# Spreading expert gates over the partitions: matmuls against a diagonal instead of a round trip through HBM

## The chip, the cores and the metric

The kernel runs on one core of a Trainium2 chip. The metric is the device time of one execution in microseconds (us). In the timed runs of the kernel before, the median of three is 327.13 us.

## The reference

Two blocks follow each other. The first adds a fake-quantised product of the layer-normed input with a context. The second is a mixture of experts with a shared expert:

```python
x = x + tanh(g_xattn[0]) * fake_quant(layernorm(x)) @ fake_quant(ctx)
t = layernorm(x).reshape(-1, 1024)                     # 1024 tokens, width 1024
scores = softmax(t @ router_w + router_b) + router_bias
gate = top2_of_16_experts(scores)                      # (tokens, 16), zero where not chosen
for e in range(16):
    h = silu(t @ ew1[e] + eb1[e]) * (t @ ew2[e] + eb2[e])        # width 256
    y += gate[:, e, None] * (h @ ew3[e] + eb3[e])
z = silu(t @ sw1 + sb1) * (t @ sw2 + sb2) @ sw3 + sb3            # shared expert, width 512
x = x + tanh(g_ffn[0]) * (y + z)
```

The kernel runs only experts that some token chose. The first two of these have written-out code (slots 0 and 1); more are handled in a loop under a condition. With the data of this case exactly two experts are chosen, so the loop never runs.

## The kernel before

The 1024 tokens are 8 tiles of 128 rows (`NT`), 4 of them (`TB`) in each of two halves of 512 tokens (`B`). The five engines have a hand-written program each, and semaphores tie them together. Every f32 operand of a matmul is split into a high and a low f16 part, so each product takes three matmuls. The order is set by how each engine's code is written; there is no scheduler.

The part that the change touches runs like this.

- TensorE (PE) computes the second half of the shared expert's up projection, `shared_up(1, c, w)`, c = 0 to 3, w = 0 and 1, 24 matmuls each (L1155). In the meantime VectorE (DVE) does the routing, and `list_experts` writes the list of chosen experts `EL` and their count `nexp`.
- DVE's `gate_column` then gives the gates of slots 0 and 1 in `gate`: a token is a partition there. The experts' hidden units need them the other way round: `GR[:, j, b, :]` is 512 gates in a row, the same on every partition, since in `SA` a hidden unit is a partition and a token is a column.
- Before, that turn is a chain: one transpose on PE (L1287), a copy from PSUM to `gateT` on DVE (L849), a write to a tensor `gate_dram` in HBM (L338), and a read that broadcasts it to 128 partitions (L342). The two transfers are issued by SyncE (SP). `g_in` tells that they have landed.
- The two experts follow in 8 units `expert_up(u)` of 48 matmuls (L1312). Of each, ScalarE (ACT) does the silu (L593), GpSimd (POOL) multiplies by the gates (L428), DVE adds the bias and multiplies the two halves (L867, signals `eu_hf`), ACT makes the high part (L599) and DVE the low part (L873).
- `finish_rows(i)` on DVE (L885 to L887, three operations on 128x1024) adds the residual terms of tile i. It stands behind certain units: one tile each behind units 0 to 3, two (tiles 4 and 5) behind unit 4, one each behind 5 and 6.
- Each engine reads the count of experts (`chosen`, L240), and branches over the loop of further experts. Then `tile_down(i)` computes the down projections of the 8 tiles on PE (L1369, 24 matmuls for tiles 0 to 3, 48 for 4 to 7), DVE adds each to `X` (L896), and SP writes the result out.

PE's wait for all of the units' hidden values before the loop of further experts stands inside the condition:

```python
n = chosen(pe)
with pe.If(n > SLOTS):
    pe.wait_ge(eu_hf, 8)
    with pe.Fori(SLOTS, n) as a:
```

Of the kernel before, what the change touches and what calls it, by code (L numbers as in the profile page):

```python
# [5 lines left out]
ALU = mybir.AluOpType  # L6
# [3 lines left out]
P = 128  # L10
# [14 lines left out]
XLINKS = 3 + NT  # L25
# [7 lines left out]
DNS = HS * WS  # L33
EPS = 1e-5
# [3 lines left out]
def build(nc, x, ctx_in, g_xattn, g_ffn, x1_scale, x1_zp, x2_scale, x2_zp, router_w, router_b, router_bias,  # L38
          ew1, eb1, ew2, eb2, ew3, eb3, sw1, sb1, sw2, sb2, sw3, sb3, out):
    x_t = x.rearrange("b (t p) d -> (b t) p d", p=P)  # L40
    gate_dram = nc.dram_tensor("gate_dram", [SLOTS * NT, P], F32, kind="Internal").ap()
# [3 lines left out]
    with es:  # L45
# [79 lines left out]
        gateT = sb("gateT", [SLOTS * NT, P], F32)  # L125
# [30 lines left out]
        GR = view(areaQ, 1024, 2048, F32, "p (j b t) -> p j b t", j=SLOTS, b=B)  # L156
        HE = [a[:, :, :].rearrange("p a n -> p (a n)").bitcast(F16).rearrange("p (h q t) -> p h q t", h=2, q=2 * HC)
# [37 lines left out]
        gate_rdy, gate_T, gateT_rdy, gd_out, g_in = sem("gate_rdy"), sem("gate_T"), sem("gateT_rdy"), sem("gd_out"), sem("g_in")  # L195
# [9 lines left out]
        xb_in, xg_rdy, xg_T, xgT_rdy = sem("xb_in"), sem("xg_rdy"), sem("xg_T"), sem("xgT_rdy")  # L205
        xgd_out, xg_in = sem("xgd_out"), sem("xg_in")
# [37 lines left out]
        def _(sp):  # L244
# [105 lines left out]

            with sp.If(n > SLOTS):
                sp.wait_ge(w3_lo, 2 * SLOTS)
                sp.wait_ge(rows_fin, NT)
                sp.wait_ge(eu_hf, 8)
                with sp.Fori(SLOTS, n) as a:
# [7 lines left out]
                    sp.wait_ge(xgT_rdy, a - 1)  # L363
                    sp.sem_inc(further, 1)
                    sp.dma_start(gate_dram[0:NT, :], gateT[0:NT, :]).then_inc(xgd_out, 16)
                    sp.wait_ge(xgd_out, 16 * a - 16)
                    sp.sem_inc(further, 1)
                    sp.dma_start(GR[:, 0, :, :].rearrange("p b t -> p (b t)"),
                                 gate_dram[0:NT, :].rearrange("(o r) p -> o (r p)", o=1).to_broadcast([P, NT * P]))\
                        .then_inc(xg_in, 16)  # L370
                    for q in range(4):
                        load_up_quarter(e, q, xw_in[q])
# [1031 lines left out]
```

## Time and profile before

| | |
|---|---|
| median of 3 runs | 327.13 us (326.59 to 327.14) |
| the profiled execution, its own time | 326.59 us |
| its span, first to last instruction | 324.7 us |
| outside the span | 1.9 us |
| PE busy | 299.0 us, 92% |
| DVE busy | 186.0 us, 57% |
| ACT busy | 104.7 us, 32% |
| POOL busy | 25.7 us, 8% |

All stretches are given from the start of the span. In the profile's tables an operation stands with its line, its engine, output and inputs, and its shape. What is in square brackets behind a row is how long its engine had been idle before, and who released it. A busy time of a matmul includes its latency, so neighbouring ones overlap: a 128x512 matmul shows 379 ns, and the step from one to the next is read from the count of matmuls in a stretch.

### The profile page before, as it was taken

Reading aid. Unit: us, or ns where it says so; the run is one execution under the profiler, and the core shown is the slowest. Engines: PE = TensorE matmul, PEld = TensorE weight load, DVE = VectorE, ACT = ScalarE, POOL = GpSimd, SP = SyncE. Lnnn points to the kernel's source line nnn. Section 1 sums busy time; section 2 is a strip of 40 time slices with the busy share of each in tenths; the row PEclk is TensorE's granted clock in tenths of the full one; section 3 lists DMA queues with packets and bytes.
Section 4 is the critical chain, followed back from the end, with each engine's and each line's share of the span. In section 5 each row is a group of like instructions: output and inputs, shape, how many; then the busy total and the mean of one; then the engine's idle time right before and its main releaser. Section 6 shows DMA issues by size and latency. Waiting matters only on the chain.

```text
span 324.7 us, 4586 instructions
## 1 busy us (share of the span) xinstructions
PE 299.0 (92%) x1892; PEld 151.5 (47%) x1892; DVE 186.0 (57%) x330; ACT 104.7 (32%) x113; POOL 25.7 (8%) x33
## 2 busy tenths in 40 slices
PE   0369879989999999999999999999999999999995
PEld 0234379964444444644444444444444344444442
DVE  2876897785698863585362565378674542110111
ACT  2888266868682450110343301313111000000000
POOL 2100120110000310000000011110121100000000
PEclk9999999999999999999999999999999999999999
DMA  7999044239960455000697600000000011300111
GB/s 285 415 314 290 1 131 131 63 96 230 308 215 0 91 105 129 2 2 0 182 342 256 219 40 2 0 0 0 2 0 0 4 67 67 129 28 36 67 65 65
DMA packets 34163, 35.55 MB, mean 109 GB/s; under 512 B 16068, under 2 KB 28380, under 8 KB 34012
## 3 DMA queue, kind: packets, MB, share of 16 engines
q1 hardware_dynamic: 34128, 35.23, 34.6%
q8 instruction: 16, 0.26, 0.3%
q14 instruction: 7, 0.06, 0.1%
q10 hardware_dynamic: 12, 0.00, 0.0%
HBM read 27.88 MB, written 4.20 MB: 99 GB/s over the span
## 4 chain that ended last, share of the span: by engine, by line
PE 80%; DVE 8%; SPq 7%; ACT 1%; DMA 1%; issue 1%; POOL 1%; DVEq 0%
PE PS L1312 26%; PE PS L1155 19%; PE PS L1369 19%; PE PS L1190 6%; PE PS L1102 6%; SPq L256 4%; DVE stats L662 2%; DVE areaW L716 2%; PE PS L1109 1%; DMA sbr<-in_L_ffn_sb_dram 1%; SPq L248 1%; DVE X L733 1%; PE PS L1171 1%; DVE wrow L742 1%; PE PS L1197 1%
## 5 line engine op out<-in xcount | busy, mean ns | idle before, releaser
L1155 PE MATMUL PS<-areaT,areaW 128*128 128x512 f16 x288 | 62.6, 379 | 1.4 <-DVE SA L747 1.4
L1155 PEld LDWEIGHTS PS<-areaT,areaW 128*128 128x128 f16 x288 | 28.0, 98 | 34.8 <-DVE SA L747 1.6
L1312 PE MATMUL PS<-areaT,area 128*128 128x512 f16 x192 | 41.6, 379 | 0.0
L1312 PE MATMUL PS<-areaT,areaW 128*128 128x512 f16 x192 | 41.6, 379 | 0.0
L896 DVE SCALAR_TENSOR_TENSOR X<-PS,cf,X 128x512 f32<-128x512 f32 x16 | 12.0, 751 | 47.6 <-PE PS L1369 47.1
L1102 PE MATMUL PS<-area,areaQ 128*128 128x512 f16 x128 | 30.5, 389 | 0.9 <-DVE area L699 0.5
L1312 PEld LDWEIGHTS PS<-areaT,area 128*128 128x128 f16 x192 | 18.8, 98 | 22.7
L1312 PEld LDWEIGHTS PS<-areaT,areaW 128*128 128x128 f16 x192 | 18.8, 98 | 22.7
L662 DVE BATCH_NORM_STATS2 stats<-X 128x6 f32<-128x512 f32 x32 | 20.5, 682 | 4.4 <-DMA X<-in_x_dram 4.2
L1369 PE MATMUL PS<-SW,areaH 128*128 128x512 f16 x96 | 22.0, 379 | 0.0
L1369 PE MATMUL PS<-areaW,QI 128*128 128x512 f16 x96 | 22.0, 379 | 0.0
L1369 PE MATMUL PS<-areaW,rows 128*128 128x512 f16 x96 | 20.9, 379 | 0.8 <-issue 0.8
L410 POOL TENSOR_TENSOR lnR<-lnV,mhalf 128x1 f32<-128x1 f32 (+1 forms) x13 | 13.5, 1035 | 100.8 <-DVE lnV L665 100.8
L428 POOL TENSOR_TENSOR SA<-SA,areaQ 128x512 f32<-128x512 f32 x8 | 10.7, 1342 | 132.8 <-ACT SA L593 132.8
L867 DVE SCALAR_TENSOR_TENSOR SA<-PS,ebu,SA 128x512 f32<-128x512 f32 x8 | 6.0, 751 | 26.3 <-POOL SA L428 26.3
L593 ACT ACTIVATE SA<-PS,ebc 128x512 f32<-128x512 f32 x8 | 5.5, 687 | 47.8 <-PE PS L1312 47.8
L1190 PE MATMUL PS<-SW,areaH 128*128 128x512 f16 x96 | 20.9, 379 | 0.0
L1102 PEld LDWEIGHTS PS<-area,areaQ 128*128 128x128 f16 x128 | 12.3, 100 | 16.0 <-DVE area L699 1.7
L489 ACT ACTIVATE rows<-X,lnB,lnA 128x1024 f32<-128x1024 f32 x8 | 9.9, 1240 | 20.4 <-DVE lnB L673 20.4
L1171 PE MATMUL PS<-areaT,areaW 128*128 128x128 f16 x256 | 14.9, 219 | 1.2 <-issue 1.2
L1369 PEld LDWEIGHTS PS<-areaW,rows 128*128 128x128 f16 x96 | 9.3, 97 | 12.4 <-issue 1.2
L1171 PEld LDWEIGHTS PS<-areaT,areaW 128*128 128x128 f16 x256 | 14.4, 98 | 1.3 <-issue 1.3
(154 smaller groups left out, 335.8 us busy)
## 6 DMA issues: line engine op xcount, KB each, us to landing
ring<-in_L_ffn_sw_dram SPq DMA_DIRECT2D x12, 512.0 KB, 4.7
X<-in_x_dram SPq DMA_DIRECT2D x8, 512.0 KB, 6.1
areaT<-in_ctx_dram SPq DMA_DIRECT2D x8, 512.0 KB, 10.8
ring<-in_ctx_dram SPq DMA_DIRECT2D x8, 512.0 KB, 4.2
ring<-in_L_ffn_ew_dram SPq DMA_DIRECT2D x16, 256.0 KB, 5.6
out_dram<-X SPq DMA_DIRECT2D x7, 512.0 KB, 2.6
ring<-in_L_ffn_ew_dram SPq DMA_DIRECT2D x2, 1024.0 KB, 5.0
areaQ<-gate_dram SPq DMA_DIRECT2D x1, 1024.0 KB, 5.4
```

The costliest lines, as they stand in the source:

```text
L256: sp.dma_start(ring[:, r % 4, :].rearrange("p (k n) -> p k n", k=KC), w.rearrange("(k p) n -> p k n", p=P)[:, :, (k // 2) * P:(k // 2 + 1) ...
L410: nc.gpsimd.tensor_tensor(lnR[:, lo:lo + n], lnV[:, lo:lo + n], mhalf[:, 0:n], ALU.pow)\
L428: nc.gpsimd.tensor_tensor(SA[:, u % 2, :], SA[:, u % 2, :], GR[:, j, b, :], ALU.mult).then_inc(eu_gated, 1)
L489: nc.scalar.activation(rows[:, i % 2, :], X[:, i, :], ACT.Identity, bias=lnB[:, i:i + 1], scale=lnA[:, i:i + 1]).then_inc(ln_xs, 1)
L662: ins = v.bn_stats(stats[:, i, 6 * h:6 * h + 6], X[:, i, h * 512:(h + 1) * 512])
L896: v.scalar_tensor_tensor(X[:, i, hs], PS[:, pb + h, :], cf[:, 11:12], X[:, i, hs], ALU.mult, ALU.add)\
L1102: mm(PS[:, AT_BANK[i] + h, :], Q1T[:, i % TB, k, :], Q2[:, k, h * 512:(h + 1) * 512], start=(k == 0), stop=False)
L1155: last = mm(PS[:, SU_BANK[half * SC + c] + w, lo:hi], SW[:, wp, 2 * c + w, k, :], XT[:, xp, k, tk], start=(k == 0 and n == 0), stop=(k == ...
L1171: mm(PS[:, 4 + 2 * c + w, tk], SW[:, 0, 2 * c + w, k, :], XT[:, xp, k, tk], start=(k == 0 and xp == 0), stop=False)
L1190: last = mm(PS[:, pb + h, :], HT[:, hp, c, i * P:(i + 1) * P], SW3[:, wp, c, hs], start=(c == 0 and n == 0), stop=(c == SC - 1 and n == 2))
L1312: last = mm(PS[:, EU_BANK[u] + w, :], W12S[j][:, wp, k, cs], XT[:, xp, k, b * S:(b + 1) * S], start=(k == 0 and n == 0), stop=(k == KC - 1 ...
L1369: last = mm(PS[:, DN_BANK[i] + h, :], ht[:, hp, q, ts], w3[:, wp, c, hs], start=(s == 0 and m == 0), stop=(s == len(parts) - 1 and m == 2))
```

## The change

The gates are now spread by PE. `split_gates` on DVE scales them by 16 and splits them into a high and a low f16 part, `gsp`. POOL multiplies the identity matrix `idh` by them, so that each 128x512 piece of `DG` holds four diagonal matrices side by side with the gates of four tiles; there are eight pieces (2 slots, 2 parts, 2 halves). PE multiplies each by a matrix of ones: every output row is then the gates themselves. The results go to the PSUM banks 0 to 3, and ACT copies them to `GR` with a scale of 1/16. The transpose, the copy to `gateT` and both transfers are gone. `DG` lies in `QI`, which is free at that time.

The eight matmuls stand between `shared_up(1, 2, 1)` and `shared_up(1, 3, 0)`, and wait for all eight pieces. ACT's four copies stand behind the silu and the high part of the shared expert's third chunk. POOL's `gate_unit` waits for these copies in place of `g_in`.

Three more things move. `finish_rows` no longer stands behind the units 2 and 3; tiles 2 and 3 are behind unit 4, 4 and 5 behind unit 5, 6 and 7 behind unit 6. On PE, SP and ACT the waits that stood just inside the condition for further experts now stand ahead of it. And the loop of further experts, which doesn't run here, gets its gates in the same new way.

```diff
@@ SP
             load_bias_columns(e1, 1, eb_in[1])
-            sp.wait_ge(gateT_rdy, 1)
-            sp.dma_start(gate_dram[:, :], gateT[:, :]).then_inc(gd_out, 16)
             for j, e in enumerate((e0, e1)):
                 load_row(e, j, b3_in)
-            sp.wait_ge(gd_out, 16)
-            sp.dma_start(GR.rearrange("p j b t -> p (j b t)"),
-                         gate_dram.rearrange("(o r) p -> o (r p)", o=1).to_broadcast([P, SLOTS * NT * P])).then_inc(g_in, 16)
...
+            sp.wait_ge(w3_lo, 2 * SLOTS)
+            sp.wait_ge(rows_fin, NT)
+            sp.wait_ge(eu_hf, 8)
             with sp.If(n > SLOTS):
-                sp.wait_ge(w3_lo, 2 * SLOTS)
-                sp.wait_ge(rows_fin, NT)
-                sp.wait_ge(eu_hf, 8)
@@ POOL
+            pool.wait_ge(gate_rdy, 1)
+            pool.wait_ge(at_done, NT)
+            for j in range(SLOTS):
+                for h in range(2):
+                    for b in range(B):
+                        nc.gpsimd.tensor_tensor(DG[:, j, h, b, :, :], idh[:, :].unsqueeze(1).to_broadcast([P, TB, P]),
+                                                gsp[:, h, j, b * TB:(b + 1) * TB].unsqueeze(2).to_broadcast([P, TB, P]),
+                                                ALU.mult).then_inc(dg_rdy, 1)
+
             def gate_unit(u):
 
                 j, b = u // 4, u // 2 % 2
-                pool.wait_ge(g_in, 16)
+                pool.wait_ge(g_rdy, 2 * j + b + 1)
@@ ACT
+            def gate_rows(idx, done, count, dst, got):
+
+                act.wait_ge(done, count)
+                nc.scalar.activation(dst, PS[:, idx, :], ACT.Copy, scale=1.0 / GS).then_inc(got, 1)
+
...
             su_silu_of(SC + 2)
             su_hi_of(SC + 2)
+            for idx in range(2 * SLOTS):
+                gate_rows(idx, g_done, idx + 1, GR[:, idx // B, idx % B, :], g_rdy)
...
             n = chosen(act)
+            act.wait_ge(eu_done, 8)
             with act.If(n > SLOTS):
-                act.wait_ge(eu_done, 8)
@@ DVE
-            def turned_gates(n, count_T, signal):
-
-                dve.wait_ge(*count_T)
-                v.tensor_copy(gateT[0:n, :], PS[0:n, 1, P:2 * P]).then_inc(signal, 1)
+            def split_gates(sl, link=link):
+
+                v.tensor_scalar(tgate[:, sl, :], gate[:, sl, :], cf[:, 1:2], None, ALU.mult)
+                link(v.tensor_scalar(gsp[:, 0, sl, :], gate[:, sl, :], GS, None, ALU.mult))
+                return v.scalar_tensor_tensor(gsp[:, 1, sl, :], gate[:, sl, :], GS, gsp[:, 0, sl, :], ALU.mult, ALU.subtract)
...
-            v.tensor_scalar(tgate[:, 0:SLOTS, :], gate[:, 0:SLOTS, :], cf[:, 1:2], None, ALU.mult).then_inc(gate_rdy, 1)
+            split_gates(slice(0, SLOTS)).then_inc(gate_rdy, 1)
             su_dve(SC + 1)
-            turned_gates(SLOTS * NT, (gate_T, 1), gateT_rdy)
             shared_row()
...
-                for i in {0: (0,), 1: (1,), 2: (2,), 3: (3,), 4: (4, 5), 5: (6,), 6: (7,)}.get(u, ()):
+                for i in {0: (0,), 1: (1,), 4: (2, 3), 5: (4, 5), 6: (6, 7)}.get(u, ()):
                     finish_rows(i)
@@ PE
-            shared_up(1, 2, 0)
-            pe.wait_ge(gate_rdy, 1)
-            nc.tensor.transpose(PS[0:SLOTS * NT, 1, P:2 * P], gate[:, 0:SLOTS, :].rearrange("p j t -> p (j t)"), idf[:, :])\
-                .then_inc(gate_T, 1)
-            shared_up(1, 2, 1)
-            for w in range(2):
-                shared_up(1, 3, w)
+            for c in (2, 3):
+                shared_up(1, c, 0)
+                shared_up(1, c, 1)
+                if c == 2:
+                    pe.wait_ge(dg_rdy, 4 * SLOTS)
+                    pe.wait_ge(el_rdy, 1)
+                    pe.wait_ge(su_hf, SC + 2)
+                    for idx in range(2 * SLOTS):
+                        for h in range(2):
+                            last = mm(PS[:, idx, :], onesh[:, :],
+                                      DG[:, idx // B, h, idx % B, :, :].rearrange("p t n -> p (t n)"), start=(h == 0),
+                                      stop=(h == 1))
+                        last.then_inc(g_done, 1)
...
-                elif u == 1:
-                    pe.wait_ge(gateT_rdy, 1)
-                elif u == 2:
-                    pe.wait_ge(su_hf, SC + 2)
+                elif u < 3:
+                    pe.wait_ge(g_rdy, 2 * u)
...
             n = chosen(pe)
+            pe.wait_ge(eu_hf, 8)
             with pe.If(n > SLOTS):
-                pe.wait_ge(eu_hf, 8)
```

Three places in the engines' orders matter. On PE, in the second half of the shared expert (rows of 128x512 matmuls with a count; what a row waits for stands in brackets), the order before is this:

```order
L1283 MATMUL PS<-areaQ,onesh 128x16 [waits m_rdy]
L1155 MATMUL PS<-areaT,areaW 128x512 x48
L1287 MATMUL PS<-idf,gate 16x128 [waits gate_rdy]
L1155 MATMUL PS<-areaT,areaW 128x512 x24
L1155 MATMUL PS<-areaT,areaW 128x512 [waits su_hf]
```

and this is the order in the same place of the changed kernel:

```order
L1296 MATMUL PS<-areaQ,onesh 128x16 [waits m_rdy]
L1168 MATMUL PS<-areaT,areaW 128x512 x72
L1307 MATMUL PS<-QI,onesh 128x512 [waits su_hf,el_rdy,dg_rdy]
L1307 MATMUL PS<-QI,onesh 128x512 x7
L1168 MATMUL PS<-areaT,areaW 128x512 [waits su_hf]
```

The transpose has gone, and 24 matmuls later there are eight matmuls of 128x512, the first of which waits for POOL.

On PE, at the end of the experts' up projections, before (L240 reads the count of experts, L1320 is the branch):

```order
L1312 MATMUL PS<-areaT,areaW 128x512 x47
L240 TENSOR_LOAD nexp [waits el_rdy]
L240 ISA x2
L1320 COMPARE_AND_BRANCH
L1322 UNCONDITIONAL_BRANCH [waits eu_hf]
```

and in the changed kernel:

```order
L1329 MATMUL PS<-areaT,areaW 128x512 x47
L242 TENSOR_LOAD nexp [waits el_rdy]
L242 ISA x2
L1338 COMPARE_AND_BRANCH [waits eu_hf]
L1339 UNCONDITIONAL_BRANCH
```

The wait for the last unit's hidden values has moved from behind the branch to the branch itself.

On DVE, from the hidden values of unit 6 to those of unit 7, before:

```order
L873 SCALAR_TENSOR_TENSOR QI<-SA,QI 128x512 [waits eu_hi]
L885 SCALAR_TENSOR_TENSOR X<-X,r,wrow 128x1024 [waits b3_in,ln_hi]
L886 SCALAR_TENSOR_TENSOR X<-wrow,tgate,X 128x1024 [waits v_chain]
L887 SCALAR_TENSOR_TENSOR X<-B3b,tgate,X 128x1024 [waits v_chain]
L867 SCALAR_TENSOR_TENSOR SA<-PS,ebu,SA 128x512 [waits eu_gated]
```

and in the changed kernel:

```order
L881 SCALAR_TENSOR_TENSOR QI<-SA,QI 128x512 [waits eu_hi]
L893 SCALAR_TENSOR_TENSOR X<-X,r,wrow 128x1024 [waits b3_in,ln_hi]
L894 SCALAR_TENSOR_TENSOR X<-wrow,tgate,X 128x1024 [waits v_chain]
L895 SCALAR_TENSOR_TENSOR X<-B3b,tgate,X 128x1024 [waits v_chain]
L893 SCALAR_TENSOR_TENSOR X<-X,r,wrow 128x1024 [waits b3_in,ln_hi]
L894 SCALAR_TENSOR_TENSOR X<-wrow,tgate,X 128x1024 [waits v_chain]
L895 SCALAR_TENSOR_TENSOR X<-B3b,tgate,X 128x1024 [waits v_chain]
L875 SCALAR_TENSOR_TENSOR SA<-PS,ebu,SA 128x512 [waits eu_gated]
```

Three more operations of 128x1024 stand ahead of the last unit's gating.

## Rows read from the trace of the kernel before

**Rows 1.** The page: PE and its clock in 40 slices; the chain that ended last.
```profile
PE   0369879989999999999999999999999999999995
...
PEclk9999999999999999999999999999999999999999
...
PE 80%; DVE 8%; SPq 7%; ACT 1%; DMA 1%; issue 1%; POOL 1%; DVEq 0%
```

**Rows 2.** The chain in order of time from 130 us: start, length, what, count.
```profile
133.57 15.56 PE PS L1155 x72
...
149.13 10.38 PE PS L1155 x48
159.51 0.11 PE PS L1287
159.62 15.54 PE PS L1155 x72
175.16 82.88 PE PS L1312 x384
258.04 0.78 issue
258.82 62.33 PE PS L1369 x288
```

**Rows 3.** Timeline, 150 to 176 us: start, length, engine, operation [idle before].
```profile
153.52 0.24 DVE L1017 TENSOR_SCALAR tgate<-gate,cf 128x16 f32<-128x16 f32 x1
...
156.53 0.69 DVE L752 SCALAR_TENSOR_TENSOR areaH<-SA,areaH 128x512 f16<-128x512 f32 x1 [0.70 <-ACT areaH L521]
...
159.86 0.73 DVE L879 TENSOR_SCALAR wrow<-wrow,cf 128x1024 f32<-128x1024 f32 x1
...
161.65 2.52 DVE L855 SCALAR_TENSOR_TENSOR area<-ring,area 128x1024 f16<-128x1024 f32 x2 [1.06 <-ACT area L582]
...
165.01 1.23 DVE L855 SCALAR_TENSOR_TENSOR area<-ring,area 128x1024 f16<-128x1024 f32 x1 [0.83 <-ACT area L582]
...
168.41 0.63 ACT L521 ACTIVATE areaH<-SA 128x512 f16<-128x512 f32 x1 [1.38 <-DVE SA L747]
...
175.19 0.69 ACT L514 ACTIVATE SA<-PS,sbT 128x512 f32<-128x512 f32 x1 [6.15 <-PE PS L1155]
```

**Rows 4.** The operations on tile SA: POOL's durations in ns, least, median, most.
```profile
L428 POOL TENSOR_TENSOR SA<-SA,areaQ x8: 1264/1264/1879, 186.4 to 258.9; 128x512 f32<-128x512 f32 x8
```

**Rows 5.** Groups of POOL's operations, shapes apart: busy us, mean ns of one.
```profile
L393 POOL TENSOR_SCALAR_AFFINE_SELECT idf<-idf 128x128 f32<-128x128 f32 x1 | 0.3, 295 | 0.2 <-POOL idf L391 0.2
L399 POOL TENSOR_SCALAR_AFFINE_SELECT idh<-idh 128x128 f16<-128x128 f16 x1 | 0.3, 294 | 0.1
```

**Rows 6.** Timeline, from unit 5 to the first down projection.
```profile
237.35 0.69 ACT L593 ACTIVATE SA<-PS,ebc 128x512 f32<-128x512 f32 x1 [6.82 <-PE PS L1312]
237.65 1.28 DVE L887 SCALAR_TENSOR_TENSOR X<-B3b,tgate,X 128x1024 f32<-128x1024 f32 x1
238.19 1.88 POOL L428 TENSOR_TENSOR SA<-SA,areaQ 128x512 f32<-128x512 f32 x1 [9.10 <-ACT SA L593]
240.10 0.75 DVE L867 SCALAR_TENSOR_TENSOR SA<-PS,ebu,SA 128x512 f32<-128x512 f32 x1 [1.16 <-POOL SA L428]
...
258.07 0.69 ACT L593 ACTIVATE SA<-PS,ebc 128x512 f32<-128x512 f32 x1 [6.82 <-PE PS L1312]
...
258.90 1.27 POOL L428 TENSOR_TENSOR SA<-SA,areaQ 128x512 f32<-128x512 f32 x1 [9.10 <-ACT SA L593]
260.21 0.75 DVE L867 SCALAR_TENSOR_TENSOR SA<-PS,ebu,SA 128x512 f32<-128x512 f32 x1 [4.39 <-POOL SA L428]
```

**Rows 7.** Timeline of PE, 14 to 21 us.
```profile
14.36 1.03 PE L1097 MATMUL PS<-idh,areaQ 128*128 128x128 f16 x8 [2.42 <-DVE areaQ L687]
15.19 3.22 PE L1102 MATMUL PS<-area,areaQ 128*128 128x512 f16 x8
...
19.51 0.62 PE L1097 MATMUL PS<-idh,areaQ 128*128 128x128 f16 x8 [1.10 <-DVE areaQ L687]
```

**Rows 8.** Two stretches: busy us by engine, granted clock, DMA share, GB/s.
```profile
150.00:175.00 25.00, 25.00 (x119) 11.36 (x117) 12.01 (x24) 6.75 (x8) 0.00 (x0) 1.00 0.73 235
175.00:258.00 83.00, 83.00 (x385) 37.45 (x383) 51.10 (x49) 18.10 (x24) 9.46 (x7) 1.00 0.09 31
```

More of the change, by code:

```diff
@@ L24 @@
 SLOTS = TOPK
-XLINKS = 3 + NT
+XLINKS = 4 + NT
 QMAX = 255.0
@@ L33 @@
 DNS = HS * WS
+GS = 16.0
 EPS = 1e-5
@@ L156, in build @@
         GR = view(areaQ, 1024, 2048, F32, "p (j b t) -> p j b t", j=SLOTS, b=B)
+        DG = QI[:, :, :].rearrange("p a n -> p (a n)").bitcast(F16)\
+            .rearrange("p (j h b t n) -> p j h b t n", j=SLOTS, h=2, b=B, t=TB)
+        DGX = view(areaQ, 2048, 1024, F16, "p (h b t n) -> p h b t n", h=2, b=B, t=TB)
         HE = [a[:, :, :].rearrange("p a n -> p (a n)").bitcast(F16).rearrange("p (h q t) -> p h q t", h=2, q=2 * HC)
@@ L362, in _ @@
                     load_row(e, 1, xb_in)
[L363 to L370, printed above, removed]
                     for q in range(4):
@@ L630, in _ @@
                         split_up_quarter(xw_in[q], 32 * a - 32, xw_hi, 0, q)
+                    for b in range(B):
+                        gate_rows(b, xg_done, 2 * a - 4 + b + 1, GR[:, 0, b, :], xg_rdy)
                     act.wait_ge(xb_in, 48 * a - 48)
@@ L1049, in _ @@
                     gate_column(SLOTS, sel[:, bass.ds(a, 1), :], linked)
-                    v.tensor_scalar(tgate[:, SLOTS, :], gate[:, SLOTS, :], cf[:, 1:2], None, ALU.mult).then_inc(xg_rdy, 1)
-                    turned_gates(NT, (xg_T, a - 1), xgT_rdy)
+                    ins = split_gates(slice(SLOTS, SLOTS + 1), linked)
+                    ins.then_inc(xg_split, 1)
+                    dve.wait_ge(xg_split, a - 1)
+                    for h in range(2):
+                        for b in range(B):
+                            v.tensor_tensor(DGX[:, h, b, :, :], idh[:, :].unsqueeze(1).to_broadcast([P, TB, P]),
+                                            gsp[:, h, SLOTS, b * TB:(b + 1) * TB].unsqueeze(2).to_broadcast([P, TB, P]),
+                                            ALU.mult).then_inc(xg_diag, 1)
                     for q in range(4):
@@ L1284, in _ @@
             shared_up(1, 1, 1)
-            shared_up(1, 2, 0)
-            pe.wait_ge(gate_rdy, 1)
-            nc.tensor.transpose(PS[0:SLOTS * NT, 1, P:2 * P], gate[:, 0:SLOTS, :].rearrange("p j t -> p (j t)"), idf[:, :])\
-                .then_inc(gate_T, 1)
-            shared_up(1, 2, 1)
-            for w in range(2):
-                shared_up(1, 3, w)
+            for c in (2, 3):
[6 more added lines that the diff above has]
+                    for idx in range(2 * SLOTS):
+                        for h in range(2):
+                            last = mm(PS[:, idx, :], onesh[:, :],
+                                      DG[:, idx // B, h, idx % B, :, :].rearrange("p t n -> p (t n)"), start=(h == 0),
+                                      stop=(h == 1))
+                        last.then_inc(g_done, 1)
             def expert_up(u):
@@ L1319, in _ @@
             n = chosen(pe)
+            pe.wait_ge(eu_hf, 8)
             with pe.If(n > SLOTS):
-                pe.wait_ge(eu_hf, 8)
                 with pe.Fori(SLOTS, n) as a:
-                    pe.wait_ge(xg_rdy, a - 1)
-                    nc.tensor.transpose(PS[0:NT, 1, P:2 * P], gate[:, SLOTS, :], idf[:, :]).then_inc(xg_T, 1)
+                    pe.wait_ge(xg_diag, 4 * a - 4)
+                    for b in range(B):
+                        for h in range(2):
+                            last = mm(PS[:, b, :], onesh[:, :], DGX[:, h, b, :, :].rearrange("p t n -> p (t n)"),
+                                      start=(h == 0), stop=(h == 1))
+                        last.then_inc(xg_done, 1)
                     pe.wait_ge(xw_lo, 4 * a - 4)
```

12 lines of the change are left out of this document (5 added, 7 removed).

## The prediction

> **What bounds the kernel now.** I read the page first: PE is busy in nearly every slice behind the first few, and the chain that ended last runs over PE for 80% of the span [rows 1]. Then the same chain in order of time [rows 2]: from 133.57 us it is one unbroken run of matmuls, 72, 48 and 72 in the shared expert, 384 in the experts' units and 288 in the down projections, interrupted only by a transpose of 0.11 us and by 0.78 us of "issue" at 258.04, where PE reads the count of experts and branches. The 384 (8 units of 48), followed at once by the 288 of L1369, also show that the loop of further experts doesn't run. So the rule for this change is simple: from 133 us on, work off PE's queue is free as long as PE doesn't wait for it, and everything put on PE's queue, a matmul or a wait, moves the end by its whole length. The step between matmuls is 15.54 / 72 = 0.216 us [rows 2].
>
> The old way of turning the gates is long (PE, DVE, a write to HBM, a read of it) but nobody waits for it: no piece of the chain from 133.57 us on belongs to a transfer, to SP or to POOL [rows 2]. Taking it away can give back only what it has on PE, the transpose.
>
> **Part 1, matmuls.** Eight of 128x512 at 0.216 us are +1.73 us, the transpose goes, -0.11 us: +1.62 us. ACT's four copies of 128x512 from PSUM cost about 0.69 us each by the silu on the same shape (2.8 us); they stand behind the high part at 168.41, and ACT is then idle for 6.15 us, until 175.19 [rows 3]. Hidden, also if PE comes 4 us later, since the next chunk comes later by as much.
>
> **Part 2, the wait for POOL.** PE now waits for all eight diagonal pieces. PE's arrival: the third block of 24 matmuls behind the transpose ends at 159.62 + 24 x 0.216 = 164.80, less 0.11: 164.69 us. POOL's start: the gates are ready at 153.52 + 0.24 = 153.76, and two more small operations of DVE, one chained, bring this to about 154.05 (an estimate from the 0.24 us of L1017, which overlap in part) [rows 3]. POOL's price: no row shows this product. The nearest is POOL's own product of two 128x512 operands, 1.264 us for f32 [rows 4]; that f16 makes it no cheaper is what the pair of selects shows, 295 ns in f32 and 294 ns in f16 [rows 5]. Eight of them alone take 10.1 us and end at 164.2 us, half a microsecond before PE comes. With nothing in their way PE would wait for nothing.
>
> But DVE is in their way. One of POOL's eight products in the experts took 1.88 us and not 1.264 us [rows 4]: it started at 238.19, while a DVE operation with two SBUF inputs was running until 238.93, and it ended 1.26 us after 238.81 [rows 6]. So POOL's read of two operands stood still until DVE was about done. In the stretch in question DVE has L752 (0.69 us, at 156.53), L879 (0.73 us, which moves up to about 157.2 because the copy ahead of it is gone) and the low parts of the weights, L855, of 1.23 us each: two from 161.65 and a third at 165.01 (and a fourth behind it) [rows 3]. If they take turns with POOL one for one, POOL gets 0.69 + 0.73 + 3 x 1.23 = 5.1 us later, less some 0.1 us at each change-over: it is ready at about 168.9, and PE waits 4.2 us. The ends: 0 if POOL is never held up, and 164.2 + 0.69 + 0.73 + 4 x 1.23 = 170.5, a wait of 5.9 us. I take 4.2, as the one row with such a meeting shows a full standstill.
>
> The Trainium skill, page "SBUF — State Buffer", section "SBUF: two separate sides", says that the port pair which DVE and GpSimd share is an exclusive lock held for a whole instruction, against a DVE instruction with two SBUF inputs or in a 2-port mode. The trace agrees for the two-input kind by the 1.88 us; for L879, which has one input, no row shows it; without its 0.73 us the sum would be 0.7 us lower. If ports were shared instead, each would only be slowed a little, and PE's wait would be near 0.
>
> What DVE loses to POOL in turn is covered: the low parts end some 4 us later, near 171 us, and PE's first expert unit, which reads them, comes at 175.16 + 1.6 + 4.2 us.
>
> **Part 3, the wait at the branch.** Before, PE went from its last expert matmul (258.04) to the first down projection (258.82) without waiting for the last unit's hidden values; tile 0 needs only those of unit 4. Now the branch itself waits for `eu_hf` to reach 8. What is queued behind it on PE: all 288 matmuls of the down projections. What must happen first: silu on ACT, product on POOL, gating on DVE. Before, these ended at 260.21 + 0.75 = 260.96 [rows 6]. The moved `finish_rows` makes it later: behind unit 6 there are now two tiles, the same pattern as behind unit 4 before, where the last DVE operation of the second tile held POOL up. There the gating ended at 240.10 + 0.75 = 240.85, 3.50 us behind the silu's start at 237.35. For unit 7, with the silu at 258.07, that gives 261.57. Then the branch: of the 0.78 us before, the read of the count is now done under the wait, and the branch and the fetch remain, something between 0.05 and 0.78; I take 0.4, the middle, as no row divides it. PE resumes at 261.97 in place of 258.82: +3.15 us. Ends: 2.2 (no hold-up, no branch: 261.01) to 3.5. The same waits on SP and ACT cost nothing: ACT has nothing behind it, and SP's first output transfer waits for a down projection that comes later still.
>
> **What is taken away elsewhere.** SP loses two transfers and two waits, so the second expert's weights are asked for earlier, and a 1 MB broadcast is gone. PE steps at 15.54 / 72 = 0.216 us beside a DMA share of 0.73 and at 82.88 / 384 = 0.216 us beside 0.09 [rows 2, 8]: matmuls don't notice transfers, and no unit of the experts waits for weights. Worth 0.
>
> **Sum.** 1.62 + 4.2 + 3.15 = 8.97 us. On the profiled execution, 324.7 us of span and 326.59 us of time, that is 333.7 and 335.6; on the median of 327.13 us, 0.54 us above it, 336.1 us.
>
> **The rivals.**
> *POOL is ready in time.* If POOL isn't held up as a whole, or its products are somewhat cheaper than 1.264 us, part 2 is near 0: 327.13 + 1.62 + 3.15 = 331.9. For it: alone it would be 0.5 us early. Against: the 1.88 us. It needs 4 of the 5.1 us of DVE's work to overlap. 0.13.
> *The clock falls.* Both new waits are about 4 us of an idle PE, longer than any after 20 us before. At the start of this trace, after a wait of 2.42 us and little work ahead of it, eight 128x512 matmuls took 3.22 us in place of 1.73, and eight transposes 1.03 us; at 19.51 the transposes take 0.62 us [rows 7]. That is the lower of the two levels, 1.2 against 2.4 GHz, though the granted clock is shown at full in every slice [rows 1]. If PE falls there once more, each fall costs at least these 1.5 us, and up to half of the 5.15 us from 14.36 to 19.51, 2.6 us: about 338 with one, 340 with two. No row of before has such a gap in its warm part, so it is open. 0.28. The Trainium skill, page "TensorE: Matmul & The Clock Gate", section "Part 1: The HAM clock gate", has an idle TensorE fall back to half its clock, which is this rival's rule; the slow start in the trace agrees with its two levels.
> *POOL's product with broadcast operands is dearer,* say 1.88 us each: POOL ends 4.9 us later, 341. 0.07.
> *The wait at the branch isn't one,* because PE's queue runs ahead of the branch: 327.13 + 1.62 + 4.2 = 333.0. Against: the 0.78 us there show that PE doesn't get ahead of its branch. 0.04.
> *The other side: not slower.* Mechanism: the 1 MB broadcast and its neighbours slow the matmuls between 160 and 175 us (by bank or by port), and without them the 72 matmuls behind the transpose shrink. It would have to give over 9 us back out of 15.54; it decides from a step of 0.09 us per matmul. The step is the same with and without transfers, so 0.03, split into 0.01 faster and 0.02 within the bound.
>
> **How the numbers follow.** The forecast, both waits without a fall of the clock, has 0.45: 333.8 to 337.9 with the ends of parts 2 and 3 most of the way. With POOL in time (331.2 to 332.3), with one or two falls of the clock (338 to 340) and the branch rival inside, the range is 331.2 to 340.0; it leaves out the dearer product, the other side and the far ends of parts 2 and 3, somewhat under 2 in 10. A measurement of this kernel can tell some 0.2%, 0.65 us, from no change; slower by more is 0.97.
>
> **What would show it.** In the profile after: PE idle about 4 us before the first matmul of the ones, released by POOL; POOL's eight products of 1.26 us or longer, lengthened where L752, L879 or L855's successors run; these in turn with gaps or longer themselves. PE idle some 3.9 us before the first down projection, released by DVE's last gating, and POOL's last product near 1.9 us. The steps inside the matmul runs unchanged at 0.216 us, or for a while near 0.4 us behind the gaps if the clock falls. It is wrong if PE goes on at once in either place, or if POOL's pieces have a length that isn't near 1.26 us.

## The result, and the profile after

| | before | changed |
|---|---|---|
| median | 327.13 us (4 runs, 326.59 to 328.25) | 337.44 us (4 runs, 335.87 to 338.61) |
| ratio | | 1.0307, 95% interval 1.0255 to 1.0359 |
| profiled execution | 326.59 us, span 324.7 us | 337.24 us, span 335.4 us |

The change costs 10.3 us. The time lies in the range and near the forecast of 336.1 us, but the steps behind it don't all hold: one wait of 4.2 us didn't come, and the other was more than twice as long. The profile shows where.

The page of the changed kernel, PE, POOL and the granted clock in 40 slices, answers to [rows 1]:

```profile
PE   0379789989999999999999999999999099999996
...
POOL 2100210200002300005600110111200100000000
PEclk9999979999999999999999999999999789999999
```

PE has a slice with nothing in it, number 32, and the granted clock is lower in it and in the next one. (A smaller dip stands in slice 6. It is not the change's: the same dip stands in the profiles of e2, e5 and e6, which are variants of the kernel before, and not in those of e4 and e9, which are variants of the changed one. In this execution everything up to the shared expert's second half comes 0.75 us later.)

The chain in order of time, its long pieces, answers to [rows 2]. L1168 is the shared expert, L1307 the eight matmuls of the ones, L1329 the experts' units, L1390 the down projections:

```profile
134.32 15.56 PE PS L1168 x72
149.89 15.56 PE PS L1168 x72
165.45 1.73 PE PS L1307 x8
167.17 10.36 PE PS L1168 x48
...
265.23 0.70 DVE QI L881
265.93 2.33 issue
268.25 63.94 PE PS L1390 x288
```

On PE nothing has changed from 134 to 260 us but the eight matmuls: the shared expert's stretch is 1.62 us longer (134.32 to 177.53, against 133.57 to 175.16), and PE doesn't wait for POOL at all. The loss comes behind it. The timeline of the changed kernel there, answering to [rows 6]:

```profile
260.45 0.69 ACT L596 ACTIVATE SA<-PS,ebc 128x512 f32<-128x512 f32 x1 [5.86 <-PE PS L1329]
261.28 1.50 POOL L426 TENSOR_TENSOR SA<-SA,areaQ 128x512 f32<-128x512 f32 x1 [9.10 <-ACT SA L596]
261.70 2.17 DVE L895 SCALAR_TENSOR_TENSOR X<-B3b,tgate,X 128x1024 f32<-128x1024 f32 x1
263.79 0.74 DVE L875 SCALAR_TENSOR_TENSOR SA<-PS,ebu,SA 128x512 f32<-128x512 f32 x1
...
268.25 17.09 PE L1390 MATMUL PS<-areaW,rows 128*128 128x512 f16 x71 [7.84 <-issue]
```

PE has stood still for 7.84 us, from 260.41. What it waits for, the last unit's gating, is there at 263.79 + 0.74 = 264.53 us. For the other 3.72 us, up to 268.25, nobody is named: "issue". (The chain above counts only 2.33 us of it, since it is led back over L881, for which PE doesn't wait.) And when PE goes on, it is slow. Two stretches of the changed kernel (busy us of PE, weight loads, DVE, ACT, POOL; then the granted clock as a share of full, DMA share, GB/s):

```profile
264.00:268.00 4.00, 0.00 (x0) 0.00 (x0) 1.22 (x2) 0.63 (x1) 0.00 (x0) 0.59 0.03 8
268.00:272.00 4.00, 3.75 (x10) 1.39 (x11) 0.00 (x0) 0.00 (x0) 0.00 (x0) 0.56 0.02 4
```

Ten matmuls in 3.75 us, where the same four microseconds of the kernel before show 20: this is the lower level, 1.2 GHz. The 288 down projections take 63.94 us in place of 62.33.

The account of the profiled executions, from the chain: 0.75 us from before 134 us; 1.62 us matmuls; 7.84 - 0.78 = 7.06 us gap; 1.61 us clock; -0.35 us behind the last operation of DVE. Together 10.7 us, the difference of the spans.

### The profile page after: what moved, and what is told of

It reads as the page before. It is cut to its first block, busy times and chain, and to the rows that moved or that the text cites. A ratio compares the mean times of both kernels' runs of the same rounds, so it can differ in the third digit from the quotient of the medians.

```text
span 335.4 us, 4614 instructions
## 1 busy us (share of the span) xinstructions
PE 304.2 (91%) x1899; PEld 154.1 (46%) x1899; DVE 190.1 (57%) x331; ACT 106.8 (32%) x117; POOL 35.9 (11%) x41
## 4 chain that ended last, share of the span: by engine, by line
PE 76%; DVE 14%; issue 4%; ACT 3%; DMA 1%; POOL 1%; ACTq 0%; DVEq 0%; POOLq 0%
PE PS L1390 19%; PE PS L1168 19%; PE PS L1329 19%; PE PS L1115 7%; PE PS L1203 6%; DVE stats L669 3%; PE PS L1184 3%; DVE X L894 2%; DVE X L893 2%; DVE X L895 1%; DMA sc<-in_g_ffn_dram 1%; PE PS L1122 1%; DVE X L740 1%; POOL lnR L399 1%; DVE SA L875 1%
## 5 line engine op out<-in xcount | busy, mean ns | idle before, releaser
L1168 PE MATMUL PS<-areaT,areaW 128*128 128x512 f16 x288 | 62.7, 379 | 1.4 <-DVE SA L754 1.4
L1168 PEld LDWEIGHTS PS<-areaT,areaW 128*128 128x128 f16 x288 | 27.9, 98 | 35.0 <-DVE SA L754 1.6
L1329 PE MATMUL PS<-areaT,area 128*128 128x512 f16 x192 | 41.6, 379 | 0.0
L1329 PE MATMUL PS<-areaT,areaW 128*128 128x512 f16 x192 | 41.6, 379 | 0.0
L1115 PE MATMUL PS<-area,areaQ 128*128 128x512 f16 x128 | 31.2, 395 | 1.1 <-issue 0.5
L1390 PE MATMUL PS<-areaW,rows 128*128 128x512 f16 x96 | 22.5, 399 | 7.8 <-issue 7.8
L1329 PEld LDWEIGHTS PS<-areaT,area 128*128 128x128 f16 x192 | 18.8, 98 | 22.6
L1329 PEld LDWEIGHTS PS<-areaT,areaW 128*128 128x128 f16 x192 | 18.8, 98 | 22.6
L1390 PE MATMUL PS<-SW,areaH 128*128 128x512 f16 x96 | 22.0, 379 | 0.0
L1390 PE MATMUL PS<-areaW,QI 128*128 128x512 f16 x96 | 22.0, 379 | 0.0
L1390 PEld LDWEIGHTS PS<-areaW,rows 128*128 128x128 f16 x96 | 9.7, 102 | 20.6 <-issue 10.5
L1184 PE MATMUL PS<-areaT,areaW 128*128 128x128 f16 x256 | 16.4, 229 | 1.2 <-issue 1.2
L1184 PEld LDWEIGHTS PS<-areaT,areaW 128*128 128x128 f16 x256 | 15.8, 103 | 1.4 <-issue 1.3
```

The costliest lines, as they stand in the source:

```text
L1115: mm(PS[:, AT_BANK[i] + h, :], Q1T[:, i % TB, k, :], Q2[:, k, h * 512:(h + 1) * 512], start=(k == 0), stop=False)
L1168: last = mm(PS[:, SU_BANK[half * SC + c] + w, lo:hi], SW[:, wp, 2 * c + w, k, :], XT[:, xp, k, tk], start=(k == 0 and n == 0), stop=(k == ...
L1184: mm(PS[:, 4 + 2 * c + w, tk], SW[:, 0, 2 * c + w, k, :], XT[:, xp, k, tk], start=(k == 0 and xp == 0), stop=False)
L1329: last = mm(PS[:, EU_BANK[u] + w, :], W12S[j][:, wp, k, cs], XT[:, xp, k, b * S:(b + 1) * S], start=(k == 0 and n == 0), stop=(k == KC - 1 ...
L1390: last = mm(PS[:, DN_BANK[i] + h, :], ht[:, hp, q, ts], w3[:, wp, c, hs], start=(s == 0 and m == 0), stop=(s == len(parts) - 1 and m == 2))
```

## The experiments

All times are medians, and the ratio is to the kernel before on the same chip. Theory F grew out of the profile after: a branch needs its target's code fetched, some 3.7 us; before, PE's sequencer reached the branch while matmuls were still queued and these covered most of it; a branch that waits can't be taken ahead of time, and the fetch comes on top of the wait.

| run | what it is | time, us | ratio, 95% interval | PE's gap at the branch, us |
|---|---|---|---|---|
| e1 | changed, wait inside again | 328.87 | 1.0044 (1.0022 to 1.0066) | 0.66 |
| e2 | before, wait ahead of the branch | 335.42 | 1.0245 (1.0196 to 1.0295) | 6.43 |
| e3 | changed, wait behind the branch | 333.42 | 1.0199 (1.0132 to 1.0266) | 4.17 |
| e4 | changed, old order of the rows | 337.31 | 1.0303 (1.0253 to 1.0353) | 6.46 |
| e5 | e2 with a short jump | 332.72 | 1.0117 (1.0049 to 1.0185) | 3.35 |
| e6 | before, count read early | 326.80 | 0.9982 (0.9956 to 1.0007) | none |
| e7 | e1, ones a block earlier | 335.92 | 1.0248 (1.0203 to 1.0293) | 0.72 |
| e8 | e1, POOL's products chained | 328.76 | 1.0034 (1.0009 to 1.0059) | 0.58 |
| e9 | e1, twelve products more on POOL | 327.81 (one run) | | 0.68 |
| e10 | e1 with the count read early | 328.38 | 1.0026 (1.0006 to 1.0045) | none |
| e11 | changed, again | 338.03 | 1.0314 (1.0285 to 1.0343) | 7.94 |
| e12 | e4 again | 336.74 | 1.0278 (1.0236 to 1.0320) | 7.06 |

### e1: the wait back inside the condition

```diff
             n = chosen(pe)
-            pe.wait_ge(eu_hf, 8)
             with pe.If(n > SLOTS):
+                pe.wait_ge(eu_hf, 8)
```

> The changed kernel with one thing undone: PE's wait for all of the units' hidden values stands again inside the condition, behind the branch. Theory F (the branch that waits can't fetch its target's code until it is taken, and this fetch of some 3.7 us, otherwise covered by the matmuls still queued, is laid bare): PE's gap ahead of the first down projection falls from 7.84 us to about 0.8 us, the clock stays at full there, and the time is 327.13 + 1.62 for the eight matmuls = 328.8 us, up to 329.5. Rival O (the new order of the rows on DVE or POOL's diagonals cost PE something by themselves): over 331 us, with idle time of PE somewhere between 165 and 260 us.

Measured: 328.87 us. This one line is 8.6 of the change's 10.3 us. The chain of e1:

```profile
166.39 1.73 PE PS L1307 x8
168.12 10.36 PE PS L1168 x48
178.47 82.88 PE PS L1329 x384
261.36 0.66 issue
262.01 62.34 PE PS L1390 x288
```

The gap is 0.66 us and the 288 matmuls have their full pace. What is left over the kernel before, 0.44% or 1.4 us, is about what the eight matmuls add to the chain (1.62 us). The new order of DVE's rows and POOL's products cost PE nothing as long as it doesn't wait for the last unit; rival O falls.

### e2: the wait alone, in the kernel before

```diff
             n = chosen(pe)
+            pe.wait_ge(eu_hf, 8)
             with pe.If(n > SLOTS):
-                pe.wait_ge(eu_hf, 8)
```

> The kernel before with this one wait of PE moved ahead of its branch, nothing else. Theory F: the last unit's gating ends 2.9 us behind PE's last expert matmul, as in the kernel before, and another 3.7 us pass before the first down projection: a gap of 6.6 us in place of 0.78, +5.8 us, and a fall of the clock behind it, +1.6 us as in the changed kernel: 334.5 us. Rival W (the wait alone, no fetch): a gap of 3.3 us, 329.7 us, or 331.3 us with a fall of the clock.

Measured: 335.42 us, +8.0 by the ratio. The timeline of e2:

```profile
260.50 0.75 DVE L867 SCALAR_TENSOR_TENSOR SA<-PS,ebu,SA 128x512 f32<-128x512 f32 x1 [4.38 <-POOL SA L428]
...
264.77 10.54 PE L1369 MATMUL PS<-areaW,rows 128*128 128x512 f16 x40 [6.43 <-issue]
```

The gating is done at 261.25, PE goes on 3.52 us later; the 288 matmuls take 64.08 us. Rival W (the wait alone) wanted 3.3 us of gap and falls.

### e3: the same wait, behind the branch

```diff
                 if i < 4:
-                    pe.wait_ge(eu_hf, 4 + i + 1)
+                    pe.wait_ge(eu_hf, 8)
```

This is on top of e1, in `tile_down`.

> The changed kernel with PE's wait moved from the branch to the first down projection behind it: the branch is free, and all four first tiles wait for the hidden values of all eight units. PE waits for the same thing as in the changed kernel. Theory F: the fetch is covered again, the gap is the last unit's chain alone, about 4.2 us, and the time is 327.13 + 1.62 + 3.4 = 332.2 us, or 333.8 us if the clock falls after 4.2 us too. Rival R (PE needs 3.7 us to start again after any long wait, or reads the clock's fall as a stop): gap 7.8 us and 337.4 us as in the changed kernel.

Measured: 333.42 us. The timeline of e3:

```profile
263.68 0.74 DVE L875 SCALAR_TENSOR_TENSOR SA<-PS,ebu,SA 128x512 f32<-128x512 f32 x1
...
264.48 10.71 PE L1390 MATMUL PS<-areaW,rows 128*128 128x512 f16 x41 [4.17 <-DVE SA L875]
```

PE goes on 0.06 us behind the gating, and the releaser is now named. The same wait costs 3.7 us less behind the branch than at it. Rival R (a long wait makes PE slow to start) falls. The clock falls here too: the 288 matmuls take 64.03 us.

### e4 and e12: the old order of the rows; e11: the changed kernel again

```diff
-                for i in {0: (0,), 1: (1,), 4: (2, 3), 5: (4, 5), 6: (6, 7)}.get(u, ()):
+                for i in {0: (0,), 1: (1,), 2: (2,), 3: (3,), 4: (4, 5), 5: (6,), 6: (7,)}.get(u, ()):
```

> The changed kernel with DVE's order of the residual rows as before: tiles 2 and 3 behind units 2 and 3, one tile behind unit 6. PE's wait stays at the branch. Theory F, with DVE's rows and POOL's product standing in each other's way at the last unit: the last gating ends 2.9 us and not 4.1 us behind PE's last expert matmul, the gap falls from 7.84 to 6.6 us, and the time from 337.4 to 336.2 us. Rival (the rows' order doesn't matter for the gap): 337.4 us.

Measured: 337.31 us in four runs, where the changed kernel had 337.44. But the profile of e4 has the shorter gap, with POOL's last product at its plain length and DVE free when it ends:

```profile
260.26 1.26 POOL L426 TENSOR_TENSOR SA<-SA,areaQ 128x512 f32<-128x512 f32 x1 [9.10 <-ACT SA L596]
261.55 0.75 DVE L875 SCALAR_TENSOR_TENSOR SA<-PS,ebu,SA 128x512 f32<-128x512 f32 x1 [4.38 <-POOL SA L426]
...
265.85 9.38 PE L1390 MATMUL PS<-areaW,rows 128*128 128x512 f16 x33 [6.46 <-issue]
```

The four runs scattered over 3 us, too much for an effect of 1.4. So both ran again side by side.

> The changed kernel itself once more, on the same chip as e12: a gap of 7.8 us on PE ahead of the down projections, about 337.4 us.

> e4 once more beside e11 (the changed kernel with the residual rows in their old order). Theory F: PE's gap is 1.4 us shorter than in e11, and the time 1.4 us less, 336.0 us. Rival (it is the same): the fall of the clock behind the gap, or the chip's spread, takes the 1.4 us back, and both stand at 337.4 us.

Measured: 338.03 (337.34 to 338.29) and 336.74 us (335.19 to 338.84), six runs each. The medians differ by 1.3 us and the gaps of the two profiles by 0.9 (7.94 against 7.06), where e4's had been 1.4 us shorter than the changed kernel's. The ranges overlap: the time leans to a gain of the old order of about one microsecond, and doesn't settle its size. Both gaps hold the fetch: from the end of the last gating to PE 3.82 us in e11 and 4.14 in e12.

### e5: a short jump

```diff
             with pe.If(n > SLOTS):
-                with pe.Fori(SLOTS, n) as a:
-                    ...
+                pe.wait_ge(eu_hf, 8)
```

> The kernel before with PE's wait ahead of its branch, as in e2, and without PE's loop of further experts (which doesn't run with this data): the branch jumps over one instruction in place of some three hundred matmuls with their weight loads. Theory F by distance (the target's code isn't there yet because it lies far behind the branch): the 3.5 us from the last gating to the first down projection vanish, the gap is the chain alone, 3.0 us in place of 6.4, and the time is 330.0 us, or 331.6 us with a fall of the clock. Rival B (any taken branch costs this fetch once its wait is over): gap 6.4 us, 335.4 us as in e2.

Measured: 332.72 us, and the gap is 3.35 us. The timeline of e5:

```profile
261.89 0.75 DVE L867 SCALAR_TENSOR_TENSOR SA<-PS,ebu,SA 128x512 f32<-128x512 f32 x1 [4.38 <-POOL SA L428]
...
263.07 9.28 PE L1341 MATMUL PS<-areaW,rows 128*128 128x512 f16 x36 [3.35 <-DVE SA L867]
```

From the end of the gating (262.64) to PE 0.43 us, against 3.52 in e2. The branch and the wait at it are the same as in e2, only the code that is jumped over is gone. (The edit is shown against e2.) So it is the distance that costs; rival B falls. The Trainium skill, page "Runtime: NRT & Kernel Launch", section "Instruction fetch mechanics", says that a taken branch to code outside of what is loaded stops the engine for a fetch; by e2 and e5 the trace agrees, with 3.1 us between them.

The fetch itself stands in the traces. The DMA queue q8 brings code in pieces of 0.016 MB; its count is 16 on the page of e2 and 15 on that of e5, whose only further edit is in PE's code (first two lines). Between the last gating and PE's next matmul, 261.25 to 264.77 us, e2 has one such piece (third line). In e5 there is no piece of code, nor any other transfer, from 258 us until PE goes on at 263.07 (fourth). In e3, where the wait stands behind the branch, the piece comes while PE still has expert matmuls to do (last, 258 to 261 us):

```profile
q8 instruction: 16, 0.26, 0.3%
q8 instruction: 15, 0.25, 0.3%
q8 instruction: 1, 0.02, 1.6%
DMA packets 0, 0.00 MB, mean 0 GB/s; under 512 B 0, under 2 KB 0, under 8 KB 0
q8 instruction: 1, 0.02, 1.8%
```

The piece starts 1.0 us behind the last gating in e2, e4, e11 and the changed kernel and 1.55 us in e12, and PE goes on 2.5 to 2.8 us behind its start. In e3 it starts at 258.3 us, 2.0 us before PE's last expert matmul ends.

Three of e5's four runs took 332.20 to 333.32 us; the fourth took 328.49 us with a mean granted clock of 1.000. The profile, of the run with 332.20 us, has the fall behind the gap (the 288 matmuls take 63.68 us) and the dip ahead of 50 us as well. So behind this gap the clock doesn't always fall, and what a fall costs is part of that difference.

### e6 and e10: read the count early

```diff
+            n = chosen(pe)
             for u in range(8):
                 expert_up(u)
 
-            n = chosen(pe)
             with pe.If(n > SLOTS):
```

> The kernel before with PE's read of the count of experts moved ahead of the eight units; the branch stays, without a wait. Theory F: the 0.78 us that PE stands still at the branch are the end of a fetch of 3.5 us which starts only 2.8 us before PE has worked off its queue, since the read of the count stands ahead of the branch; with the read gone from there the branch is taken earlier and the gap shrinks by about the length of the read, at least 0.3 us and to zero at best: 326.5 to 327.0 us. Rival (the fetch starts when the queue is empty, or the read costs nothing): 0.78 us stay, 327.3 us.

Measured: 326.80 us, ratio 0.9982 (0.9956 to 1.0007). In the chain of e6 the "issue" at the branch is gone:

```profile
175.83 82.88 PE PS L1312 x384
258.71 62.17 PE PS L1369 x288
```

The 0.78 us of before were thus what the queue didn't cover of read, branch and fetch: the piece of code starts 2.2 us ahead of the end of PE's last expert matmul before (255.8 against 258.04) and 3.1 us ahead in e6 (255.6 against 258.71). The time moves by 0.6 us, the right size, but the interval still includes no change.

> As e1, with PE's read of the count ahead of the eight units, as in e6. If the parts add up, PE's gap at the branch is 0 in place of 0.7 us and the time 328.9 - 0.7 = 328.2 us, still 0.9 us above the kernel before, which is the eight matmuls less what the branch gives back.

Measured: 328.38 us, with the gap gone as well; against e1's 328.87 from another chip that is 0.5 us, and still above the kernel before. No kernel that was run with the matmuls of the ones came out faster than the kernel before.

### e7: the ones a block earlier

The block of eight matmuls moves up by 24, between `shared_up(1, 2, 0)` and `shared_up(1, 2, 1)`.

```diff
                 shared_up(1, c, 0)
-                shared_up(1, c, 1)
                 if c == 2:
                     ...
+                shared_up(1, c, 1)
```

> As e1 (PE's wait inside the condition), with the eight matmuls of the ones one block of 24 matmuls earlier, between the two halves of the third chunk. PE then gets there at about 160.3 us, 4.5 us before POOL's eight products end at 164.8 us. If the wait for POOL is as cheap as the trace after shows (0.7 us to spare, which this uses up 5.2 us of), PE stands still for 4.5 us, and the clock falls behind it as after the 4.17 us of e3: 328.9 + 4.5 + 1.6 = 335 us. If a wait here were covered by PE's queue: 328.9 us.

Measured: 335.92 us, 7.1 over e1 (6.7 by the two ratios). The chain of e7 shows it:

```profile
154.73 9.91 POOL QI L417 x8
164.64 0.05 issue
164.69 3.08 PE PS L1306 x8
167.77 16.05 PE PS L1168 x72
```

PE waits 4.56 us, and then the clock is down: eight matmuls in 3.08 us in place of 1.73, the next 72 in 16.05 in place of 15.56, together 1.84 us. The wait that the prediction had forecast exists, it only begins a block earlier; in the changed kernel PE comes 0.7 us after POOL has ended.

### e8: POOL's products one after the other

```diff
+                        if j or h or b:
+                            pool.wait_ge(dg_rdy, 4 * j + 2 * h + b)
                         nc.gpsimd.tensor_tensor(DG[:, j, h, b, :, :], ...
```

> As e1, with each of POOL's eight products waiting for the one before it, so that there is a short pause between them. In the changed kernel the products run without pause, and DVE's operations are the ones that stand still. Theory T (who waits takes over at the next pause): DVE's operations get in between, POOL's last product ends up to 5 us later, at 166 to 170 us, and PE waits up to 4 us: 329.5 to 333 us. Rival P (POOL keeps ahead of DVE whatever the pause): POOL ends some 0.5 us later, PE waits for nothing, 328.9 us.

Measured: 328.76 us. The timeline of e8, with POOL's eight products and two of DVE's five operations beside them:

```profile
154.35 11.25 POOL L419 TENSOR_TENSOR QI<-idh,gsp 128x512 f16<-128x512 f16 x8 [37.44 <-DVE gsp L859]
...
156.77 1.41 DVE L761 SCALAR_TENSOR_TENSOR areaH<-SA,areaH 128x512 f16<-128x512 f32 x1 [0.70 <-ACT areaH L521]
158.09 1.52 DVE L889 TENSOR_SCALAR wrow<-wrow,cf 128x1024 f32<-128x1024 f32 x1
...
165.65 1.90 PE L1309 MATMUL PS<-QI,onesh 128*128 128x512 f16 x8 [0.73 <-POOL QI L419]
```

The eight take 11.25 us in place of 9.90, four of them 1.38 or 1.91 us long, and PE waits 0.73 us; the time doesn't show so little. Most of the 1.35 us is the pauses themselves: products that meet nobody start 1.12 us apart here and 1.0 us apart in the changed kernel, which makes some 0.9 us over seven steps (an estimate from these steps). The rest is one more meeting with DVE, four long products in place of three. DVE gets its turn between two products in both kernels, with a pause and without. So theory T's 1 to 5 us were too much, rival P's nothing too little, and the expectation's view that in the changed kernel only DVE stands still is wrong: POOL stands still too, as the section on the prediction shows.

### e9: what makes POOL's product cheap

Behind the eight products, each of these three times, with inputs `a32`, `b32`, `a16`, `b16` that are read-only columns and an output that nobody reads:

```diff
+            trials = [(o32, a32, b32), (o16, a16, b16),
+                      (o32 as 4 x 128, a32[:, 0:P] broadcast, b32[:, 0:TB] broadcast),
+                      (o16 as 4 x 128, a16[:, 0:P] broadcast, b16[:, 0:TB] broadcast)]
```

> As e1, with twelve products of 128x512 added on POOL behind the eight of the gates, into a tile that nobody reads, three each of: f32, f16, f32 with broadcast operands, f16 with broadcast operands (the operands' forms are those of the gates' products). The gates' products took 1.04 us where f32 without a broadcast takes 1.26 us. Theory H (the half-size type is what makes them cheaper, against the prediction's reading of the selects): both f16 forms 1.04 us, both f32 forms 1.26 us. Rival Q (the broadcast operands make them cheaper): both broadcast forms 1.04 us, the other two 1.26 us. PE and the end of the kernel don't notice: about 328.9 us.

The added products in e9, durations in ns (least, median, most) with the first and the last start, in three stretches of time: the last two of the f16 ones, then f32 with broadcast operands (with the last f16 one in the first row), then f16 with broadcast operands:

```profile
L435 POOL TENSOR_TENSOR tr<-areaT x2: 1155/1318/1482, 172.1 to 173.6; 128x512 f16<-128x512 f16 x2
L435 POOL TENSOR_TENSOR tr<-areaT x3: 1039/1040/1155, 173.6 to 176.0; 128x512 f32<-128x512 f32 x2, 128x512 f16<-128x512 f16 x1
L435 POOL TENSOR_TENSOR tr<-areaT x2: 1040/1040/1041, 176.0 to 177.1; 128x512 f32<-128x512 f32 x2
L435 POOL TENSOR_TENSOR tr<-areaT x3: 1040/1041/1367, 177.1 to 179.3; 128x512 f16<-128x512 f16 x2, 128x512 f32<-128x512 f32 x1
```

With broadcast operands a product takes 1.04 us in f32 as in f16: rival Q. Without, f16 takes 1.155 us and f32 1.264 us (the gates' own products). So both do something, and the broadcast does the most; theory H falls. The three plain f32 products fell beside DVE's work on the weights and took 2.13 to 2.25 us each, so their free price is not from this run. One of the plain f16 ones (1.48 us) and the last two with broadcast f16 operands (1.37 and 2.1 us) are longer than their kind and fell beside DVE's work as well.

## Why the prediction was right in its range, and which of its steps failed

**What bounds the kernel: right.** From 134 us on the end moved by exactly what was put on PE's queue: matmuls, wait, clock.

**Part 1, the eight matmuls: right.** +1.62 us forecast, +1.62 us in the chain, 1.4 us in the time of e1. ACT's four copies are hidden, as said; they took 2.04 us.

**Part 2, "PE waits 4.2 us" for POOL: wrong; PE waits for nothing.** Both of the signs named for this came: PE goes on at once there, and POOL's pieces aren't near 1.26 us. POOL and DVE do take turns as the prediction said; it is the sizes that failed. POOL's eight and DVE's operations beside them:

```profile
154.87 9.90 POOL L417 TENSOR_TENSOR QI<-idh,gsp 128x512 f16<-128x512 f16 x8 [37.53 <-DVE gsp L857]
...
157.29 1.16 DVE L759 SCALAR_TENSOR_TENSOR areaH<-SA,areaH 128x512 f16<-128x512 f32 x1 [0.70 <-ACT areaH L519]
158.37 1.52 DVE L887 TENSOR_SCALAR wrow<-wrow,cf 128x1024 f32<-128x1024 f32 x1
...
161.82 2.05 DVE L863 SCALAR_TENSOR_TENSOR area<-ring,area 128x1024 f16<-128x1024 f32 x1 [1.93 <-ACT area L580]
```

And POOL's eight one after the other: the first three, the next two, the last three (ns: least, median, most; first and last start).

```profile
L417 POOL TENSOR_TENSOR QI<-idh,gsp x3: 1040/1041/1041, 154.9 to 156.9; 128x512 f16<-128x512 f16 x3
L417 POOL TENSOR_TENSOR QI<-idh,gsp x2: 1484/1487/1490, 157.9 to 159.3; 128x512 f16<-128x512 f16 x2
L417 POOL TENSOR_TENSOR QI<-idh,gsp x3: 1037/1037/2020, 160.8 to 162.8; 128x512 f16<-128x512 f16 x3
```

The first term that failed is the price. The product was put at 1.264 us, from POOL's f32 product, on the grounds that the selects cost the same in f16 and f32. It is 1.04 us, since its operands are broadcast (e9), a property the row it came from didn't have, and the first three start 1.0 us apart. Eight alone would thus take 8.0 us (an estimate from the first row), not 10.1.

The second is what the meetings with DVE cost POOL, put at 5.1 us less 0.4 us for the change-overs: it is 9.90 - 8.0 = 1.9 us. L759 is 1.16 us and was 0.69, L887 1.52 and was 0.73, the first L863 2.05 and was 1.23 [rows 3]: DVE loses 2.1 us on these three, as each first waits for the product that is running. The product behind it then waits for DVE in turn, and three are long: two by 0.45 us and one by 0.98. So a turn costs POOL less than the whole length of DVE's operation, and only three of the forecast's five operations came in time to cost it anything. POOL ended at 164.77, PE came at 165.45. Rival "POOL is ready in time", with 0.13, is what happened in this part, by way of the cheaper product and the fewer and shorter meetings. With the product at 1.264 us POOL would have ended some 1.8 us later and PE would have waited about 1 us (an estimate from these rows).

L887 has one tensor input in SBUF, and it and POOL stood still for each other too, 1.52 us against 0.73. The Trainium skill ("SBUF — State Buffer", "SBUF: two separate sides") has such an operation of DVE take the shared port pair when it runs in a 2-port mode; the 1.52 us agree with that, though no row names the mode.

**Part 3, the wait at the branch: right that it is there and why, wrong in size by 3.9 us.** The term was "+3.15 us" and measured 7.06. It has two parts. The chain of the last unit was put at 3.53 us behind PE's last matmul and is 4.12 (POOL's product got its turn ahead of DVE's last row this time and took 1.50 us, and that row stood still, 2.17 us in place of 1.28). The rest, "I take 0.4, the middle", is 3.72 us. The bound of 0.78 us was the mistake: it was read from a row where the fetch ran under queued matmuls, so it was the uncovered end of it, not its price. e2 and e3 show the two apart, e5 shows that the distance of the jump makes the price, the traces of e2 and e3 show when the code arrives, and e6 that the 0.78 us go away when the branch can be reached earlier. The prediction even used the covered 0.78 us as evidence that PE doesn't get ahead of its branch. It does: in the kernel before the code starts to come 2.2 us before PE's last expert matmul ends. But a wait at the branch is a wait all the same, so the rival built on this isn't what happened.

**The clock: a rival at 0.28 that came true.** The prediction gave at least 1.5 us for a fall; measured 1.61 us. It fell behind every gap of 4.17 us and more in the profiles here (e2, e3, e4, e7, e11, e12 and the changed kernel), and behind one of 3.35 us in the profile of e5, but not in every run of e5. The Trainium skill ("TensorE: Matmul & The Clock Gate", "Part 1: The HAM clock gate") has an idle TensorE fall to half its clock; the trace agrees, with 0.59 and 0.56 of full granted in the two stretches above. The forecast of the time stayed close since 4.2 us too much in part 2 stood against 3.9 and 1.6 us too little in part 3 and the clock. That is luck of the sum, not a merit of its terms.

**The waits on SP and ACT, the transfers taken away:** worth 0, as forecast; e1 has them all and is 1.4 us above the kernel before.

## What to carry to other kernels

Put no wait at a branch, or ahead of one, that the branch's usual way doesn't need: behind the branch the same wait lets the engine's queue cover the branch and its fetch (here 3.7 us less). A stall read from a row that lies under other work is a remainder, not a price; before it is used as a bound, ask what it would be if its cover were gone. And a price for one operation taken from another should share its operands' access patterns, not only its size and type. Where several operations run in a row, look at each one's length: three of the eight products here hid their standstill in one merged row.

## What the runs showed of the hardware that was not expected

- A taken branch over some three hundred matmuls costs PE 3.5 to 4.1 us from the end of its wait to its next matmul (3.52 in e2, 3.55 in e4, 3.72 in the changed kernel, 3.82 in e11, 4.14 in e12), over one instruction 0.43 us (e5). In this time one piece of code is fetched, about 1 us in flight (1.09 us in the changed kernel). Reached in time, the branch costs nothing (e6).
- POOL's product of 128x512 takes 1.264 us in f32, 1.155 us in f16, and 1.04 us with broadcast operands in either.
- POOL and DVE stand still for each other in both directions and take turns operation by operation, even when POOL has its next product queued: products of 1.04 us took 1.49 and 2.02 us, and DVE's operations of 0.69, 0.73 and 1.23 us took 1.16, 1.52 and 2.05.
- The profile shows the granted clock at full in the first 20 us of the kernel before, where eight matmuls took 3.22 us [rows 7]. The trace's record of the clock has its first entry at 17.61 us, so what is shown ahead of that is no reading; in the later falls the record and the pace agree. The step between matmuls is the surer sign.
